# Shared expert groups split around the expert jobs, with the start of attention and the final combine inside the last stage

### What is the reference?

```
x = x + 0.5 * moe(layernorm(x))      # x: 8 x 512 x 256, float32, 4096 tokens
x = x + attention(layernorm(x))      # gated linear attention, 4 heads, 64 keys, 128 values
x = x + 0.5 * moe(layernorm(x))      # the same weights

moe(x):    weights = top 2 of softmax(x @ router_w + router_b), 8 experts
           shared  = gelu(x @ sw1 + sb1) @ sw2 + sb2              # 256 -> 512 -> 256, every token
           expert  = gelu(x @ rw1[e] + rb1[e]) @ rw2[e] + rb2[e]  # two of eight experts a token
           return shared + sum over e of weights[e] * expert[e]
attention: q, k, v, g, decay = projections of x
           S = exp(decay) * S + k^T v,  o = masked intra-chunk part + q S
           return (rmsnorm(o) * gnorm * silu(g)) @ Wo
```

### What does the change do?

Of the eight shared groups, five (`SH`) run before the jobs and three (`LATE`) behind them, after the shared weights have been loaded and split a second time. The exponential and the gates are computed before the first group's split, the job owners before the slot tables. An object `end` runs inside the last stage of an expert layer: in the first layer it loads and splits attention's weights and adds, normalizes and scales its first group; in the second it is the combine, whose groups 0 to 3 are placed between the late groups' steps on VectorE and groups 4 to 7 behind them. The late groups' transposed rows have buffers of their own. In attention the product that updates the state is made per head (64 keys by 128 values) in place of per pair of heads (128 by 256).

```diff
+LATE = 3
+SH = G - LATE
@@ scalar
             w.w2_high(act, 0)
+            act.wait_ge(exp_in, 1)
+            act.activation(probs[:, :, :], probs[:, :, :], ACT.Exp).then_inc(exp_out, 1)
             hidden(shared_bias, 0, 0, False)
             high(0, False)
-            act.wait_ge(exp_in, 1)
-            act.activation(probs[:, :, :], probs[:, :, :], ACT.Exp).then_inc(exp_out, 1)
-            for g in range(1, G - 1):
+            for g in range(1, SH):
                 hidden(shared_bias, g, g, True)
                 high(g, True)
-            hidden(shared_bias, G - 1, G - 1, True)
-            w1_high(1, G)
-            high(G - 1, True)
-            job_high(Job(0, 0), G)
+            w1_high(1, SH)
+            job_high(Job(0, 0), SH)
+            act.wait_ge(tables_ready, 1)
             all_jobs(act, job, last=JOBS - 1)
             job(Job(0, JOBS - 1), False)
+            for n in range(LATE):
+                i = SH + JOBS + n
+                if n < 2:
+                    end.scalar(act, n)
+                hidden(shared_bias, i, i, True)
+                high(i, True)
+                if n == 0:
+                    w2_high(JOBS + 1, i)
@@ vector
             dve.tensor_tensor(chosen[:, :, :], best[:, :, :], next_best[:, :, :], ALU.add).then_inc(chosen_done, 1)
+            gates()
             low(0)
...
             for n in range(CHUNKS):
                 name_slots(n)
-                if n == CHUNKS - 1:
...
-                shared(n + 2)
+                if n + 2 < SH:
+                    low(n + 2)
+                if n + 1 < SH:
+                    add(n + 1, n + 1)
...
+            dve.tensor_copy(k.job_expert[:, :], owner[:, :]).then_inc(experts_known, 1)
             dve.wait_ge(chunk_found, CHUNKS)
...
             final = Job(0, JOBS - 1)
-            low(G + final.number, final.width)
+            job(final, False)
+            w.w2_low(dve, JOBS)
             take(final.ahead(-1), True)
-            w.w2_low(dve, JOBS)
+            late = SH + JOBS
+            low(late)
             take(final, True)
+            w.w2_low(dve, JOBS + 1)
+            low(late + 1)
+            end.vector(dve, 0)
+            add(SH, late)
+            end.vector(dve, 1)
+            low(late + 2)
+            end.vector(dve, 2)
+            add(SH + 1, late + 1)
+            end.vector(dve, 3)
+            add(SH + 2, late + 2)
+            end.vector(dve, 4)
@@ tensor
             for n in range(CHUNKS):
-                shared_first(n + 2)
-                second(n + 1, True)
+                if n + 2 < SH:
+                    shared_first(n + 2)
+                if n + 1 < SH:
+                    second(n + 1, True)
                 find_slots(n)
-            shared_first(G - 2)
-            second(G - 3, True)
-            shared_first(G - 1)
-            second(G - 2, True)
             turn(Job(0, 0), False)
             job_first(Job(0, 0))
             turn(Job(0, 1), True)
-            second(G - 1, True)
             all_jobs(pe, job, first=1, last=JOBS - 1)
             job_first(Job(0, JOBS - 1))
             job_second(Job(0, JOBS - 2))
+            late_first(0)
             job_second(Job(0, JOBS - 1))
+            for n in range(1, LATE):
+                late_first(n)
+                late_second(n - 1)
+            late_second(LATE - 1)
@@ new classes; each has sync, scalar, gpsimd and vector
+class Combine:
+    R = 5
+    def sync(self, sp):
+        def load(g):
+            sp.dma_start(self.got[:, g % self.R, :, :, :], self.y_rows[g]).then_inc(self.got_in[g % self.R], 16)
+        sp.wait_ge(self.k.rows_stored, 16 * Job(0, JOBS).tiles_before)
+        for g in range(self.R):
+            load(g)
+        for g in range(G):
+            sp.wait_ge(self.added, GT * (g + 1))
+            sp.dma_start(self.out_rows[g], self.k.x[:, GT * g:GT * (g + 1), :]).then_inc(self.stored, 16)
+            if g + self.R < G:
+                load(g + self.R)
+    def vector(self, dve, n):
+        for g in ((), (0, 1), (2,), (3,), range(4, G))[n]:
+            self.gated(dve, g)
+class AttentionStart:
+    def sync(self, sp):
...
+        sp.wait_ge(self.k.rows_stored, 16 * Job(0, JOBS).tiles_before)
+        self.load_outputs(sp, 0, False)
+    def scalar(self, act, n):
+        part = (slice(0, 512), slice(512, WALL))[n]
+        act.wait_ge(self.w_in_in[n], 32)
+        act.activation(self.w_hi[:, :, part], self.w_in[:, :, part], ACT.Copy).then_inc(self.w_hi_done, 1)
+    def gpsimd(self, pool):
...
+        self.rsqrt(pool, 0)
+    def vector(self, dve, n):
+        if n == 0:
...
+        if n == 1:
+            dve.wait_ge(self.k.based, 1)
+            self.add_outputs(dve, 0, slice(0, 8))
+            self.statistics(dve, 0)
+            self.aggregate(dve, 0)
+        if n == 2:
+            self.scale(dve, 0)
@@ attention, tensor
                     for a in range(2):
-                        last = product(s_ps[:, 256 * a:256 * a + 256],
-                                       [(k_dec[:, c % 2, 2 * a:2 * a + 2, :].rearrange("p h d -> p (h d)"),
-                                         v32[:, c % 2, 256 * a:256 * a + 256])])
+                        for i in range(2):
+                            h = 2 * a + i
+                            last = product(s_ps[DK * i:DK * i + DK, a * DV:(a + 1) * DV],
+                                           [(k_dec[:, c % 2, h, :], v32[:, c % 2, h * DV:(h + 1) * DV])])
```

More of the change, by code:

```diff
@@ L256, in w2_low, with ffn @@
                           ALU.subtract).then_inc(self.w2_split, 1)
-def ffn(nc, k, dram, w, name):
+def ffn(nc, k, dram, w, name, end):
     with ExitStack() as ctx:
@@ L349, in ffn, with xT @@
         found_ps = route_ps[:, TE + E:TE + E + 2 * COLS]
+        def xT(n, g):
+            early, late = ((k.xT_hi, k.xT_late_hi), (k.xT_lo, k.xT_late_lo))[n]
+            return early[:, :, g * GN:(g + 1) * GN] if g < SH else late[:, :, (g - SH) * GN:(g - SH + 1) * GN]
         def turn_bufs(g):
@@ L417, in _ @@
             pool.wait_ge(rows_stored, 16 * Job(0, JOBS).tiles_before)
+            end.gpsimd(pool)
         @block.sync
@@ L462, in _ @@
             load_b2(Job(0, JOBS - 1), e, True)
+            sp.wait_ge(w.w1_split, JOBS + 1)
+            sp.dma_start(w.w1_in[:, :, :], dram["sw1"].rearrange("(k p) h -> p k h", p=P)).then_inc(w.w1_loaded, 16)
+            sp.wait_ge(w.w2_split, JOBS + 1)
+            sp.dma_start(w.w2_in[:, :, :], dram["sw2"].rearrange("(k p) d -> p k d", p=P)).then_inc(w.w2_loaded, 16)
+            sp.wait_ge(hid_done, KH * SH)
+            end.sync(sp)
         @block.scalar
@@ L632, in _, with gates @@
             link(dve.tensor_tensor(logits[:, :, :], logits[:, :, :], logit_ps[:, :, 1, :], ALU.add))
+            def gates():
+                dve.wait_ge(exp_out, 1)
+                link(dve.tensor_reduce(total[:, :], probs[:, :, :], AX_X, ALU.add))
+                link(dve.reciprocal(total[:, :], total[:, :]))
+                link(dve.tensor_tensor(probs[:, :, :], probs[:, :, :], total[:, :].unsqueeze(2).to_broadcast([P, TILES, E]),
+                                       ALU.mult))
+                dve.wait_ge(chosen_done, 1)
+                link(dve.scalar_tensor_tensor(out=k.gate[:, :, :], in0=probs[:, :, :], scalar=0.5, in1=chosen[:, :, :],
+                                              op0=ALU.mult, op1=ALU.mult))
+                dve.tensor_tensor(picked[:, 0, :, :], k.gate[:, :, :], best[:, :, :], ALU.mult)
+                link(dve.tensor_tensor(picked[:, 1, :, :], k.gate[:, :, :], next_best[:, :, :], ALU.mult))
+                link(dve.tensor_reduce(k.pair_gate[:, :, :], picked[:, :, :, :], AX_X, ALU.add))
             def highest(out, of, n):
@@ L659, in ends @@
                 link(dve.tensor_reduce(start[:, n, :], behind[:, n, :, :], AX_X, ALU.add))
-                link(dve.tensor_tensor(end[:, n, :], start[:, n, :], counts, ALU.add))
+                link(dve.tensor_tensor(end_of[:, n, :], start[:, n, :], counts, ALU.add))
             ends(0, jobs[:, 1, :])
             dve.tensor_scalar(start[:, 0, :], start[:, 0, :], float(FULL), None, ALU.min)
-            link(dve.tensor_scalar(end[:, 0, :], end[:, 0, :], float(FULL), None, ALU.min))
+            link(dve.tensor_scalar(end_of[:, 0, :], end_of[:, 0, :], float(FULL), None, ALU.min))
             dve.tensor_tensor(units[:, 1, :], jobs[:, 0, :], jobs[:, 1, :], ALU.add)
-            link(dve.tensor_tensor(units[:, 0, :], end[:, 0, :], start[:, 0, :], ALU.subtract))
+            link(dve.tensor_tensor(units[:, 0, :], end_of[:, 0, :], start[:, 0, :], ALU.subtract))
             link(dve.scalar_tensor_tensor(out=units[:, 1, :], in0=units[:, 0, :], scalar=-2.0, in1=units[:, 1, :],
@@ L673, in _ @@
             dve.tensor_scalar(half_slot[:, :], start[:, 1, :], SLOTS / 2, float(FULL * SLOTS), ALU.mult, ALU.add)
-            link(dve.tensor_tensor(single_slot[:, :], start[:, 1, :], end[:, 0, E - 1:E].to_broadcast([P, E]), ALU.add))
```

(130 more changed lines are left out.)

291 lines of the change are left out of this document (114 added, 177 removed).

### What did one profiled run look like?

One profiled execution on the slowest core, in us unless ns is written; L12 is line 12 of the kernel. 1 busy time (PEld: TensorE's weight loads), 2 busy tenths in 40 slices (PEclk: granted clock), 3 DMA queues, 4 the chain that ended last, 5 costly groups with the idle time before them and its releaser, 6 DMA issues. The chain is left out here.

```text
span 1312.3 us, 22276 instructions
## 1 busy us (share of the span) xinstructions
PE 1147.0 (87%) x7259; PEld 1040.8 (79%) x7259; DVE 867.8 (66%) x1749; ACT 693.7 (53%) x1160; POOL 464.3 (35%) x497
## 2 busy tenths in 40 slices
PE   3999999999996199999999999789899999999930
PEld 3988889988896178888888888679798888889930
DVE  4368766666664467977987886654785666666617
ACT  3453466666663155465556556373444666666600
POOL 3200337777764311211111111140005377777520
PEclk8599999999999589999999999757899999999965
DMA  6100236656662311101000000040004466666519
GB/s 229 65 1 1 85 113 201 202 193 192 190 193 83 133 32 33 33 0 32 32 2 30 0 1 0 2 146 16 0 5 128 142 191 206 190 192 196 171 66 354
DMA packets 88138, 133.94 MB, mean 102 GB/s; under 512 B 9060, under 2 KB 57096, under 8 KB 88072
## 3 DMA queue, kind: packets, MB, share of 16 engines
q1 hardware_dynamic: 68256, 87.84, 21.1%
q0 software_dynamic: 14976, 40.91, 10.1%
q10 hardware_dynamic: 4840, 4.36, 1.0%
HBM read 100.05 MB, written 33.03 MB: 101 GB/s over the span
## 5 line engine op out<-in xcount | busy, mean ns | idle before, releaser
L396 POOL DMA_INDIRECT ffn_rows_in<-xn_rows,slot_tokens x156 | 179.4, 1150 | 240.9 <-issue 131.9
L844 PE MATMUL ffn_out_ps<-ffn_w_hi,ffn_h_hi 128*128 128x256 f32 x880 | 254.8, 290 | 8.0 <-DVE ffn_w_lo L255 7.7
L844 PE MATMUL ffn_out_ps<-ffn_w_lo,ffn_h_hi 128*128 128x256 f32 x880 | 250.7, 285 | 0.0
L844 PE MATMUL ffn_out_ps<-ffn_w_hi,ffn_h_lo 128*128 128x256 f32 x880 | 250.5, 285 | 0.0
L404 POOL DMA_INDIRECT slot_y<-ffn_rows_out,slot_outs x156 | 171.5, 1099 | 151.1 <-DVE ffn_rows_out L606 113.3
L575 DVE TENSOR_TENSOR ffn_h_lo<-ffn_h,ffn_h_hi 128x512 fp32r<-128x512 f32 (+1 forms) x248 | 147.6, 626 | 98.4 <-ACT ffn_h_hi L505 98.2
L505 ACT ACTIVATE ffn_h_hi<-ffn_h 128x512 fp32r<-128x512 f32 (+1 forms) x248 | 138.9, 585 | 119.4 <-PE ffn_out_ps L844 119.3
L844 PEld LDWEIGHTS ffn_out_ps<-ffn_w_hi,ffn_h_hi 128*128 128x128 f32 x880 | 170.3, 194 | 9.4 <-DVE ffn_w_lo L255 8.1
L844 PEld LDWEIGHTS ffn_out_ps<-ffn_w_lo,ffn_h_hi 128*128 128x128 f32 x880 | 170.6, 194 | 0.5
L844 PEld LDWEIGHTS ffn_out_ps<-ffn_w_hi,ffn_h_lo 128*128 128x128 f32 x880 | 170.3, 194 | 0.0
L496 ACT ACTIVATE ffn_h<-ffn_hid_ps,job_b 128x512 f32<-128x512 f32 (+1 forms) x184 | 112.0, 621 | 86.5 <-PE ffn_hid_ps L831 74.0
(11 more groups left out here) (291 smaller groups left out, 2715.7 us busy)
## 6 DMA issues: line engine op xcount, KB each, us to landing
ffn_w_in<-in_rw SPq DMA_DIRECT2D x92, 512.0 KB, 3.9
xn_rows<-ffn_early SPq DMA_DIRECT2D x16, 512.0 KB, 2.9
attn_expert_out<-slot_y SPq DMA_DIRECT2D x8, 1024.0 KB, 5.5
ffn_combine_got<-slot_y SPq DMA_DIRECT2D x8, 1024.0 KB, 9.7
ffn_b_in<-in_rb SPq DMA_DIRECT2D x46, 128.0 KB, 4.1
x<-in_x SPq DMA_DIRECT2D x4, 1024.0 KB, 7.2
out_x<-x ACTq DMA_DIRECT2D x8, 512.0 KB, 8.9
ffn_rows_in<-xn_rows,slot_tokens POOLq DMA_INDIRECT x156, 3.4
```

The costliest lines, as they stand in the source:

```text
L396: pool.indirect_dma_start(rows_in[j.at][:, t, :], None, dram["xn_rows"], bass.IndirectOffsetOnAxis(ap=k.slot_tokens[:, j.cols + t:j.cols + ...
L844: last = pe.matmul(out_ps[:, t // 2, (t % 2) * D:(t % 2 + 1) * D], h[:, c, t * P:(t + 1) * P], w2[:, c, :], start=(c == 0 and n == 0 and t ...
```

### How fast was the old version?

| what | value |
|---|---|
| profiled execution | 1314.0 us, span 1312.3 us |
| PE busy | 1147.0 us, 87% |
| DVE / ACT / POOL busy | 867.8 / 693.7 / 464.3 us |
| PE busy in 300 to 400 us (jobs of the first expert layer) | 97.47 us, granted clock 1.00 |
| PE busy in 96 to 100 us (slot tables begin) | 0.51 us |
| PE busy in 700 to 800 us (attention) | 95.33 us, granted clock 1.00 |
| DMA share in 1280 to 1300 us (combine) | 1.05, 393 GB/s |

### What was predicted before the run?

TensorE was taken as the limit while it has rows, so its idle time between stages counted. Gains of 62 us against 50 us of new idle time gave net about 12 us: 1301 us, range 1281 to 1320 us.

### Did it help?

Change in run time: +0.41%.

The changed kernel takes 1320.34 us (median of seven runs, 1316.79 to 1321.74), the kernel before 1314.21 us on the same chips (seven runs). The ratio is 1.0041, 95% interval 1.0025 to 1.0057: slower by about 6 us. The forecast was 1301 us, faster than before.

The account below looks back on a forecast made before the run.

Parts of the forecast that it names:

- the 62 us forecast: Ends of both expert layers: total gains from late groups, covered weight splits and a quicker attention start, 62 us.
- About 25 us of new idle time a layer, 50 us in all: Behind each layer's slot tables: TensorE idle awaiting gathered rows, 4 us before the second job, 3 us of half clock.
- 22 us gained at attention's start: First expert layer's end: 28 us of late work fills the wait before attention's transposes, about 9 us staying idle.
- 5 us from the last job's weight split: End of the first expert layer: late shared work now covers the last job's weight split, gaining 5 us.
- 5 us from a quicker start: Start of attention behind the first expert layer: a quicker start gains 5 us.
- The end 53 us after the last job in place of 50 us: Second layer's end: four combine groups run beside late groups, so 28 us more work costs little; 25 us gained.
- I give them nothing: Attention's state products per head: they stream as many columns as before, so no gain was counted.
- The way to the other side that I named: Both layer ends: VectorE delays the last group, with a 30 us bubble behind the tables; about 1325 us, slower 0.20.
- two sums of 50 and 62 us: Whole kernel: 50 us of new idle time behind the tables against 62 us of gains, net about 12 us.

### Why was the prediction wrong?

The main cause of the measured outcome: the change opens about 27 us of lost time behind the slot tables of the first layer and 25 us in the second, as forecast, and the ends of the layers give back only 44 us of the 62 us forecast. Nearly all that is missing lies at the end of the first layer, 16 us in place of 32 us, and most of it is one wait. ScalarE's queue held the split of attention's weights in front of the first late group's GELUs, and TensorE stood for 8.2 us and went on at a granted clock of 0.50. With only that order turned round, the split behind the GELUs, the kernel takes 1309.4 us (0.9972 of before), with it 1320.3 us (1.0041).

The lost time behind the tables is why the change brings little even so: the three shared groups that went behind the jobs had covered the way from the slot tables to the first gathered rows. Without them TensorE waits 16.2 us (first layer) and 15.7 us (second) for those rows. Putting one group back into that hole, wholly behind the slot search, took the kernel from 1305.0 to 1291.2 us; having the tables and gathers earlier, by working out the job owners behind the tables again, took it from 1309.4 to 1301.2 us.

Point by point. The rows from which the first layer is reckoned, in each pair first the kernel before and then the changed one (the last matmul of the second product of the last job but one, and attention's first decay logits, a bias add on VectorE):

```profile
409.19 0.28 PE L844 MATMUL ffn_out_ps<-ffn_w_hi,ffn_h_lo 128*128 128x256 f32 x1
402.68 0.28 PE L879 MATMUL ffn_out_ps<-ffn_w_hi,ffn_h_lo 128*128 128x256 f32 x1
...
464.44 0.16 DVE L1229 TENSOR_TENSOR attn_z<-attn_k_ps,attn_bgk 128x16 f32<-128x16 f32 x1
475.44 0.17 DVE L1317 TENSOR_TENSOR attn_z<-attn_k_ps,attn_bgk 128x16 f32<-128x16 f32 x1 [2.58 <-PE attn_k_ps L1595]
```

- "About 25 us of new idle time a layer, 50 us in all": right in size. In the first layer the second product of the last job but one ended at 409.5 us before and ends at 402.95 us now, 6.6 us earlier, where three groups of 11.2 us were taken out: 27 us lost. They are the wait of 16.2 us, 3.4 us before job 1 (the 2.5 us before job 0 are old), 1.1 us for VectorE, and about 6 us of half clock, where the forecast had 3 us: the first products of jobs 0 and 1 take 7.6 and 8.4 us, 5.5 us at the full clock. In the second layer the last job's first product went from 9.5 us behind the kernel before at the layer's start to 0.6 us behind, so 25 us were lost there.
- In this sum two errors cancelled, which is luck. The tables were to come 1 us later and TensorE to be out of work from 139 us; the tables come 2.7 us earlier (139.7 against 142.4 us), since TensorE reaches the last slot search sooner, and TensorE is out of work from 135.4 us. The gathers take back the gain. With the job owners put back behind the tables the first transposes of gathered rows came 5.3 us earlier for tables that came 2.45 us earlier, so the likeliest reason is that the experts' next weight loads, brought forward by the early owners, run beside the third and fourth gather. A load held back with the tables left in place was not tried.
- "22 us gained at attention's start, 5 us from the last job's weight split, 5 us from a quicker start", 32 us in the first layer: this is the step that failed. From the end of that second product to attention's first decay logits it was 54.9 us before (409.5 to 464.44 us) and is 72.5 us now (402.95 to 475.44 us), for 33.6 us more matmul work (3 x 11.2 us): 16 us gained, half of the forecast. Of the missing 16 us, 10.9 us are the wait on ScalarE with its half clock, by the run with ScalarE's weight splits put behind the late group's steps, where the logits come at 464.5 us. The sum asked of each engine whether it was busy, but not in which order its queue would meet a wait: a load issued at 408.5 us stood in front of work that was ready at 406.3 us.
- The quicker start brought 2.2 us of its 5 us. The loads of the output projection, the norm and the decay weights are still issued in attention's own block, and with the row preparation gone from in front of them TensorE waits for them in the open, 5.3 us. From the first transposes to the decay logits it is 10.0 us (465.46 to 475.44 us) against 12.2 us before (452.21 to 464.44 us). TensorE's wait for a weight split at this place fell from 3.8 to 1.6 us. What is left of the missing 16 us, some 2 us, no run takes apart.
- "The end 53 us after the last job in place of 50 us", second layer: right. The last job's rows are taken from PSUM at 1266.0 us and the span ends at 1318.9 us, 52.9 us; before it was 50.3 us (1261.96 to 1312.3 us). The second layer with its combine became 2.9 us shorter (from 9.5 us behind at its first statistics, 861.13 against 851.65 us, to 6.6 us behind at the end); the forecast was 5 us. From the last job's first product, 0.6 us behind, to the end it is 6.0 us more for 33.6 us more matmul work: 27.6 us gained of the 30 us forecast.
- State products per head, "I give them nothing": right. From attention's first to its eighth decay logits it is 329.1 us before and 329.4 us after. Behind them, up to the second layer's first statistics, the changed kernel makes up some 2 us; no run takes this apart.
- The way to the other side that I named, VectorE holding back the last group, exists (4.3 and 6.1 us of waits) but is not the reason. With ScalarE's weight splits moved these waits are 5.8 and 6.1 us; taking them down to 2.2 us each by another order on VectorE made the kernel 3.7 us slower, 1313.1 against 1309.4 us.

So the forecast of 12 us faster was two sums of 50 and 62 us set against each other. The loss held; the gain was short by some 18 us, 11 of which are one wait. A difference of two large terms should have carried a wider range than 39 us.

The Trainium skill, page "Trainium Architecture — The Big Picture", section "Inside one NeuronCore", says that each engine has its own instruction stream and that they meet only through semaphores. The trace agrees and shows the other side of it: within its stream ScalarE stood at the wait for a load from 406.3 us and left a ready GELU behind it until 416.4 us. The page "DMA: Bandwidth & Descriptors" of the Trainium skill, section "Issuing engines are not separate DMA queues", says that transfers started by different engines run on the same 16 DMA engines and interleave. The traces agree: in 2.9 us of the kernel with the owners ahead of the tables SyncE's loads moved 0.54 MB and GpSimd's gathers 0.12 MB, and the fourth gather is used 5.0 us after its issue, in place of 2.7 us where the later loads go out behind the first transposes.

### What carries over to other kernels?

Before work is moved to cover a hole at the end of a stage, look at what it covers now. Here one group of 11.2 us, taken from the ends of both layers and put back into the holes at their starts, made the kernel 18 us faster (1309.4 to 1291.2 us), 9 us a layer. What must stay is as much as the hole is long, and it must stand behind the step that opens it (the slot search), not ahead of it; otherwise it delays what the hole waits for, and brings 4.4 us in place of the 18 us. When a step of the next stage is started early, put its wait on each in-order queue behind all work of the current stage that is ready by then, above all when its load is issued only a moment earlier.

### What did the runs show of the hardware?

Four gathers of one tile each by GpSimd land later when several plain loads run beside them. The last tile was used 2.7 us after its issue where one 512 KB weight load ran beside the gathers, and 5.0 us after it where that load was over before them but two more of 512 KB and one of 128 KB were issued in 145.4 to 147.1 us. The second layer shows 3.0 and 5.3 us. That the loads are the reason is argued from the traces; no run moved them alone. So knowing the experts 2 us earlier did not help the first job: it brought forward loads that its start does not need (the next job's first weights, its own second weights and bias).

In the changed kernel the granted clock fell to 0.50 in the last microsecond of the 4.3 us in which TensorE waited on VectorE (454 to 455 us), and it was back at 1.00 in 461 to 462 us, after some 6 us of matmuls at the slower step; the group's second product ran from 455.1 to about 463.6 us, 8.5 us where 5.8 us are its time at the full clock. So a wait of 4.3 us cost 7 us of TensorE's time, and yet an order on VectorE that took most of such waits away did not make the kernel faster (1313.1 against 1309.4 us).
